# Pre-norm attention and RWKV channel mix: v product from split operands, one DVE step moved, token mix in another form

## The chip, the cores and the metric

One core of one Trainium2 chip runs the whole program. The metric is the device time of one execution in microseconds, as the median of the runs shown. A second source is one profiled execution, whose instructions carry start times and durations. Engines are named as in the profile: PE is the matmul engine and PEld its weight loads, DVE the vector engine, ACT the activation engine, POOL the GpSimd engine, SP the engine that issues the DMAs.

## What is computed

The input x has 32 sequences of 512 tokens with 256 features, all float32. The reference, cut to what matters:

```python
xn = layernorm(x)
q, k = rmsnorm(xn @ wq.T + bq, qn), rmsnorm(xn @ wk.T + bk, kn)   # 16 heads of 16, clipped to +-1e4
v = xn @ wv.T + bv
x = x + softmax(mask(q @ k.T / 4)) @ v @ wo.T + bo                 # causal, window of 64 tokens
xn = layernorm(x)
x_prev = concatenate([zeros, xn[:-1]])
xr, xk = mu_r * xn + (1 - mu_r) * x_prev, mu_k * xn + (1 - mu_k) * x_prev
x = x + sigmoid(xr @ Wr.T) * (square(relu(xk @ Wk.T)) @ Wv.T)
```

## The kernel before

The sequences go through a software pipeline. `schedule` calls, for each engine, `body(s, lead, front, attend, ffn)` once for each step of the pipeline. In one body four sequences are in work: `e` = s+2 is normalised and turned (`lead`), `f` = s+1 is projected to q, k and v, and its q and k are normalised and split into three bf16 parts (`front`), `s` does attention (`attend`), and `g` = s-1 does the channel mix (`ffn`). The first three bodies and the last three lack some of these parts; the last two have no `front`, the last has `ffn` alone. The 28 bodies between run in a hardware loop of two bodies. A sequence is 4 tiles of 128 tokens (`TILES`), the 256 features are 2 blocks of 128 (`KT`). Order on each engine is the order in which `body` writes the instructions; engines are coupled only by counting semaphores. SP issues all DMAs, in its own written order.

The parts that the change and the prediction touch:

- **v product.** `project_v` (L935) multiplies a tile of `xT` (float32, features on partitions) by `w_v` (float32) through `token_product` (L911): 2 products of 256 columns a tile. The trace shows each float32 product as two weight loads and two matmuls, so four of each per tile. `project_qk` (L917) makes q and k of a tile otherwise: x and the weights are split into a high part and a rest in float32r, `xT_hi`, `xT_lo`, `w_qk_hi`, `w_qk_lo`, and 3 products for each of the 2 feature blocks, of 512 columns, are added up on top of a bias matmul. On PE a body begins with `project_qk(0)` and `project_v(0)`; the other three tiles stand among the first scores (`scores_a`), at `QK_AT` and `V_AT`.
- **x, turned.** `transposes` (L905) writes x of `e` to `bank_t`; ACT copies it to `xT` (L600) and, rounded to float32r, to `xT_hi` (L604); POOL subtracts the two for `xT_lo` (L422). This ends a body. The next body's `project_qk(0)` waits for `xT_lo`.
- **LN2.** At the top of a body DVE waits for POOL's `rstd2` (L431), writes the four tiles `xn2` (`normalise`, L662, in the memory of `kact`), then runs `clip(f, 0)` (L671), which evicts the first q/k tile, then the row maxima of the scores (`maximum`, L692). PE turns `xn2` after the fourth `scores_a` (L907), ACT copies it to `x2T` (L538), which has one column of zeros ahead of the 512 tokens, so that `x2T[:, k, 0:L]` is the shifted input.
- **Token mix.** For each of the four pairs (xk and xr, two feature blocks; counter `c`), ACT writes (1 - mu) times the shifted input (L484) and mu times the input (L491, into `rest`, whose memory is shared with the q/k split), POOL adds them (`mix`, L355). For xk, ACT then rounds to `xk_hi` (L500) and POOL subtracts for `xk_lo` (L360). `ffn_k` on PE (L1039) waits for `xk_lo`. ACT has `v_and_squares(f, 1)` between pairs 1 and 2. POOL's `output` (L386) of the same sequence group ends the body before it, and waits for `xn2`.
- **Squares.** `squares` (L464) on ACT squares a tile of q and k, reading it with a step of 8 elements (features are stored as `g r h`) and writing it contiguously as `g h r`; DVE sums groups of 16 (`sum_squares`, L680). The last one stands between the two parts of the negated row maxima that ACT makes (L555, L561). After them DVE makes a third (L840), SP loads all three into `q_st` (L283), and `scores_b(s, 0)` (L990) waits for them.

## Time and profile before

| what | value |
|---|---|
| median of 3 runs | 1751.65 us (1749.53 to 1755.63) |
| the profiled execution, its own time | 1751.31 us |
| its span, first to last instruction | 1749.5 us |
| busy: PE | 1660.7 us, 95% |
| busy: PEld | 1220.1 us, 70% |
| busy: DVE | 1278.2 us, 73% |
| busy: ACT | 1172.1 us, 67% |
| busy: POOL | 885.0 us, 51% |
| mean granted PE clock | 0.984 of 2.4 GHz |

The last two columns of a group's row in the profile are its total busy time and the mean duration of one instruction. Matmuls overlap in their records: the duration of one holds its latency, and the pace of a run of them is the distance between starts. A stretch `xN` in the timeline is N instructions merged, with the start of the first and the time to the end of the last.

### The profile page before, as it was taken

Reading aid. Unit: us, or ns where it says so; the run is one execution under the profiler, and the core shown is the slowest. Engines: PE = TensorE matmul, PEld = TensorE weight load, DVE = VectorE, ACT = ScalarE, POOL = GpSimd, SP = SyncE. Lnnn points to the kernel's source line nnn. Section 1 sums busy time; section 2 is a strip of 40 time slices with the busy share of each in tenths; the row PEclk is TensorE's granted clock in tenths of the full one; section 3 lists DMA queues with packets and bytes.
Section 4 is the critical chain, followed back from the end, with each engine's and each line's share of the span. In section 5 each row is a group of like instructions: output and inputs, shape, how many; then the busy total and the mean of one; then the engine's idle time right before and its main releaser. Section 6 shows DMA issues by size and latency. Waiting matters only on the chain.

```text
span 1749.5 us, 59028 instructions
## 1 busy us (share of the span) xinstructions
PE 1660.7 (95%) x22405; PEld 1220.1 (70%) x22405; DVE 1278.2 (73%) x2969; ACT 1172.1 (67%) x2209; POOL 885.0 (51%) x828
## 2 busy tenths in 40 slices
PE   1589999999999999999999999999999999999985
PEld 1457777777777777777777777777777777777664
DVE  3677777777777777777777778777777787777752
ACT  0457766667767666777666687766677776667743
POOL 5234546455555545555555555555555546455333
PEclk9799999999999999999999999999999999999997
DMA  2322234333223433323443323344332334433220
GB/s 66 95 74 70 80 102 110 104 94 91 81 80 107 110 99 99 86 78 84 111 110 99 99 74 85 90 111 111 96 90 79 87 96 110 111 87 95 63 67 25
DMA packets 265072, 157.70 MB, mean 90 GB/s; under 512 B 16034, under 2 KB 264611, under 8 KB 264868
## 3 DMA queue, kind: packets, MB, share of 16 engines
q1 hardware_dynamic: 264868, 154.47, 32.8%
q8 instruction: 190, 3.11, 0.8%
q14 instruction: 14, 0.11, 0.0%
HBM read 35.40 MB, written 16.78 MB: 30 GB/s over the span
## 4 chain that ended last, share of the span: by engine, by line
PE 93%; POOL 2%; DVE 2%; issue 1%; ACT 1%; DMA 0%; SPq 0%; POOLq 0%; DVEq 0%; ACTq 0%
PE bank_p L914 20%; PE bank_p L930 10%; PE bank_o L1016 10%; PE bank_s L990 9%; PE bank_s L996 7%; PE bank_o L914 7%; PE bank_t L1039 5%; PE bank_s L966 4%; PE bank_o L974 4%; PE bank_t L907 4%; PE bank_t L1032 4%; PE bank_s L974 3%; PE bank_o L966 3%; PE bank_p L903 2%; PE bank_s L1093 1%
## 5 line engine op out<-in xcount | busy, mean ns | idle before, releaser
L584 ACT ACTIVATE prob<-bank_s 128x512 f32<-128x512 f32 x512 | 305.1, 596 | 123.0 <-PE bank_s L996 119.8
L996 PEld LDWEIGHTS bank_s<-q_st,k_st 99*128 99x128 bf16 (+1 forms) x4096 | 188.5, 100 | 80.6 <-issue 27.7
L996 PE MATMUL bank_s<-q_st,k_st 99*128 99x64 bf16 (+1 forms) x4096 | 207.2, 194 | 0.0
L379 POOL TENSOR_TENSOR parts<-rest,parts 128x512 bf16<-128x512 f32 x128 | 150.6, 1177 | 105.1 <-ACT parts L524 105.1
L990 PE MATMUL bank_s<-mask_b,ident_b 128*128 128x512 bf16 x512 | 199.6, 390 | 4.3 <-DMA q_st<-neg_p 4.3
L453 ACT ACTIVATE v_own<-bank_p 128x256 f32<-128x256 f32 x128 | 48.4, 378 | 217.9 <-PE bank_p L914 217.1
L692 DVE TENSOR_REDUCE smax<-bank_s 128x4 f32<-128x512 f32 x256 | 166.3, 681 | 20.2 <-PE bank_s L974 20.2
L692 DVE TENSOR_REDUCE smax<-bank_o 128x4 f32<-128x512 f32 x256 | 166.3, 681 | 18.4 <-PE bank_o L974 18.4
L464 ACT ACTIVATE sq<-qk 128x512 f32<-128x512 f32 x128 | 152.1, 1188 | 7.9 <-DVE qk L671 6.4
L409 POOL TENSOR_SCALAR rstd<-mv 128x4 f32<-128x4 f32 x32 | 7.4, 230 | 294.9 <-DVE mv L658 294.9
L369 POOL TENSOR_SCALAR x_in<-x_in,mv,rstd 128x256 f32<-128x256 f32 x128 | 155.9, 1225 | 0.2 <-POOL rstd L411 0.2
L422 POOL TENSOR_TENSOR xT_lo<-xT,xT_hi 128x512 fp32r<-128x512 f32 x64 | 81.1, 1269 | 134.8 <-ACT xT_hi L604 134.8
L914 PE MATMUL bank_p<-w_v,xT 128*128 128x256 f32 x512 | 139.2, 394 | 0.3 <-issue 0.3
L355 POOL TENSOR_TENSOR xr<-xr,rest 128x512 f32<-128x512 f32 x64 | 81.5, 1273 | 106.4 <-ACT rest L491 106.4
L706 DVE STREAM_TRANSPOSE o_tok<-bank_o 128x512 f32<-128x512 f32 x128 | 90.3, 706 | 58.5 <-PE bank_o L1016 58.5
L930 PE MATMUL bank_p<-w_qk_hi,xT_hi 128*128 128x512 f32 x256 | 127.1, 496 | 0.0
L386 POOL TENSOR_TENSOR x<-x,gate 128x256 f32<-128x256 f32 x128 | 89.4, 728 | 59.9 <-DVE kact L662 47.9
L680 DVE TENSOR_REDUCE rms_v<-sq 128x32 f32<-128x512 f32 x128 | 87.1, 680 | 36.8 <-ACT sq L464 36.8
L749 DVE SCALAR_TENSOR_TENSOR rest<-bank_t,qk_scale,parts 128x256 f32<-128x256 f32 x128 | 60.6, 473 | 71.5 <-ACT parts L520 70.7
L974 PEld LDWEIGHTS bank_o<-k_st,q_st 96*64 96x64 bf16 x2048 | 95.3, 110 | 21.4
L730 DVE TENSOR_TENSOR x<-x,bank_p 128x256 f32<-128x256 f32 x96 | 40.0, 417 | 95.8 <-PE bank_p L914 95.8
L671 DVE TENSOR_SCALAR qk<-bank_p 128x512 f32<-128x512 f32 x128 | 87.9, 686 | 29.6 <-PE bank_p L930 24.1
(132 smaller groups left out, 4452.6 us busy)
## 6 DMA issues: line engine op xcount, KB each, us to landing
q_st<-parts SPq DMA_DIRECT2D x384, 128.0 KB, 2.5
k_st<-parts SPq DMA_DIRECT2D x384, 128.0 KB, 2.5
x_in<-x SPq DMA_DIRECT2D x32, 512.0 KB, 3.9
x<-x SPq DMA_DIRECT2D x32, 512.0 KB, 3.5
out<-x SPq DMA_DIRECT2D x32, 512.0 KB, 2.9
q_st<-neg_p SPq DMA_DIRECT2D x96, 16.0 KB, 2.1
xT<-wqkT SPq DMA_DIRECT2D x1, 512.0 KB
w_v<-wvT SPq DMA_DIRECT2D x1, 256.0 KB
```

The lines of the kernel that those rows point to most:

```text
L369: nc.gpsimd.tensor_scalar(x_in[:, t, :], x_in[:, t, :], mv1[:, t, 0:1], rstd1[:, t:t + 1], ALU.subtract, ALU.mult).then_inc(xn1_ready, 1)
L379: nc.gpsimd.tensor_tensor(parts[:, 2, :, P * t:P * t + P], rest[t % 2][:, :, :], parts[:, 1, :, P * t:P * t + P], ALU.subtract).then_inc(p ...
L464: nc.scalar.activation(sq[t % 2][:, :].rearrange("p (g h r) -> p g h r", r=HD, h=GROUP), qk[:, t, :].rearrange("p (g r h) -> p g h r", r=H ...
L584: nc.scalar.activation(prob[n % 3][:, :, :].rearrange("p h q -> p (h q)"), bank_s[n % 2][:, :], ACT.Exp).then_inc(prob_ready, 1)
L692: nc.vector.tensor_reduce(smax[:, t, 4 * c:4 * c + 4], bank_a[n % 4][:, :].rearrange("p (h k) -> p h k", h=4), AX.X, ALU.max).then_inc(max ...
L914: last = nc.tensor.matmul(dst, lhs(k), w[:, k, :], start=(first and k == 0), stop=(k == KT - 1))
L930: last = nc.tensor.matmul(bank_p[0][:, :], x_half[:, k, P * t:P * t + P], w_half[:, k, :], start=False, stop=(k == KT - 1 and x_half is xT ...
L966: nc.tensor.matmul(dst[rows, :], ident_b[:, rows], mask_a[min(t, 1)][:, :, :].rearrange("p h k -> p (h k)"), start=True, stop=False, skip_ ...
L974: last = nc.tensor.matmul(dst[WINDOW * half:WINDOW * half + WINDOW, P * (j + 1) - (hi - lo):P * (j + 1)], q[0:STACK, h, WINDOW * i:hi], k[ ...
L990: nc.tensor.matmul(dst[:, :], ident_b[:, :], mask_b[min(i, 1)][:, :, :].rearrange("p h q -> p (h q)"), start=True, stop=False, skip_group_ ...
L996: last = nc.tensor.matmul(dst[P - (hi - lo):P, WINDOW * j:WINDOW * j + WINDOW], k[0:ROWS, h, lo:hi], q[0:ROWS, h, WINDOW * i:hi], start=Fa ...
L1016: last = nc.tensor.matmul(cells[:, quad // 2, quad % 2, 2 * (i % 2):2 * (i % 2) + 2, :], v[:, t, h, :], prob[n % 3][:, j, :], start=True, ...
```

## The change

Four edits. (1) `w_v` is split at the start into `w_v_hi` and `w_v_lo` in float32r, and `project_v` makes six products a tile from `xT_hi` and `xT_lo`, as `project_qk` does. The buffer `xT` is gone: ACT writes turned x of `e` into `x2T`, POOL reads it there for `xT_lo`; ACT's waits protect the two uses of `x2T` from each other, and PE waits for `xT_lo` where it waited for `xT_hi`. (2) `clip(f, 0)` stands ahead of LN2's wait and `normalise` on DVE. (3) `squares` reads contiguously and writes with a step of 16 elements. (4) The mix is shifted input plus mu times a difference: POOL forms the difference of input and shifted input once for each feature block (`delta`, two more POOL instructions a sequence), ACT multiplies it by mu for each pair (one instruction instead of two), POOL adds the shifted input.

```diff
@@ buffers
-        w_v = sb("w_v", [P, KT, D])
+        w_v_hi = sb("w_v_hi", [P, KT, D], FP32R)
+        w_v_lo = sb("w_v_lo", [P, KT, D], FP32R)
-        one_minus_mu = sb("one_minus_mu", [P, 2, KT])
-        xT = sb("xT", [P, KT, L])
-        x2_mu = [r[:, :, :].rearrange("p b n -> p (b n)") for r in rest]
+        x2_delta = [r[:, :, :].rearrange("p b n -> p (b n)") for r in rest]
-        w_qk, w_k = xT, xr[:, :, 0:D]
+        w_qk, w_k, w_v = x2T[:, :, 0:L], xr[:, :, 0:D], xr[:, :, D:2 * D]
@@ POOL
+            def delta(s, g, k, attend):
+                pool.wait_ge(x2T_ready, g.after(KT, k + 1))
+                if k == 0:
+                    pool.wait_ge(part2_ready, (s if attend else g).after(TILES, TILES))
+                nc.gpsimd.tensor_tensor(x2_delta[k], x2T[:, k, 1:L + 1], x2T[:, k, 0:L], ALU.subtract)\
+                    .then_inc(delta_ready, 1)
             def mix(g, c):
...
-                nc.gpsimd.tensor_tensor(xm, xm, x2_mu[c % 2], ALU.add).then_inc(mixed, 1)
+                nc.gpsimd.tensor_tensor(xm, xm, x2T[:, k, 0:L], ALU.add).then_inc(mixed, 1)
...
                 if ffn:
+                    delta(s, g, 0, attend)
+                    delta(s, g, 1, attend)
                     mix(g, 0)
...
@@ ACT squares
-                nc.scalar.activation(sq[t % 2][:, :].rearrange("p (g h r) -> p g h r", r=HD, h=GROUP),
-                                     qk[:, t, :].rearrange("p (g r h) -> p g h r", r=HD, h=GROUP),
+                nc.scalar.activation(sq[t % 2][:, :].rearrange("p (g h r) -> p g r h", r=HD, h=GROUP),
+                                     qk[:, t, :].rearrange("p (g r h) -> p g r h", r=HD, h=GROUP),
@@ ACT halves
-                nc.scalar.activation((xr, xk)[which][:, k, :], x2T[:, k, 0:L], ACT.Copy,
-                                     scale=one_minus_mu[:, which, k:k + 1])
-                if c == 0:
-                    act.wait_ge(part2_ready, (s if attend else g).after(TILES, TILES))
-                if past(count := g.after(2 * KT, c - 1)):
-                    act.wait_ge(mixed, count)
-                nc.scalar.activation(x2_mu[c % 2], x2T[:, k, 1:L + 1], ACT.Copy,
+                act.wait_ge(delta_ready, g.after(KT, k + 1))
+                nc.scalar.activation((xr, xk)[which][:, k, :], x2_delta[k], ACT.Copy,
                                      scale=mu_col[:, which, k:k + 1]).then_inc(halves_ready, 1)
@@ ACT copy of xn2, turned
-                                act.wait_ge(halves_ready, count)
+                                act.wait_ge(mixed, count)
+                            if front:
+                                act.wait_ge(xT_lo_ready, f.after(KT, KT))
@@ ACT copies of x, turned
                             if past(count := e.after(TILES, 0)):
+                                act.wait_ge(qk_done, count)
                                 act.wait_ge(v_done, count)
-                        nc.scalar.activation(xT[:, k, :], bank_t[k][:, :], ACT.Copy).then_inc(xT_ready, 1)
...
+                            if ffn:
+                                act.wait_ge(mixed, g.after(2 * KT, 2 * KT))
+                        nc.scalar.activation(x2T[:, k, 1:L + 1], bank_t[k][:, :], ACT.Copy)
@@ DVE start
-            const(nc.vector.tensor_scalar(one_minus_mu[:, :, :], mu_col[:, :, :], -1.0, 1.0, ALU.mult, ALU.add))
-            for w, w_hi, w_lo in ((w_qk, w_qk_hi, w_qk_lo), (w_k, w_k_hi, w_k_lo)):
+            for w, w_hi, w_lo in ((w_qk, w_qk_hi, w_qk_lo), (w_k, w_k_hi, w_k_lo), (w_v, w_v_hi, w_v_lo)):
@@ DVE body
+                if front:
+                    clip(f, 0)
                 if ffn:
                     dve.wait_ge(ln2_rstd, g.after(1, 1))
...
                     normalise(xn2, x1[g.parity], mv2, rstd2, xn2_ready)
-                if front:
-                    clip(f, 0)
@@ PE project_v
-                token_product(bank_p[1][:, 0:D], lambda k: xT[:, k, P * t:P * t + P], w_v, True, v_done)
+                for k in range(KT):
+                    for x_half, w_half in ((xT_hi, w_v_hi), (xT_hi, w_v_lo), (xT_lo, w_v_hi)):
+                        last = nc.tensor.matmul(
+                            bank_p[1][:, 0:D], x_half[:, k, P * t:P * t + P], w_half[:, k, :],
+                            start=(k == 0 and x_half is xT_hi and w_half is w_v_hi),
+                            stop=(k == KT - 1 and x_half is xT_lo))
+                last.then_inc(v_done, 1)
@@ PE body, at the turn of xn2 and ahead of scores_b
-                            pe.wait_ge(xT_hi_ready, f.after(KT, KT))
+                            pe.wait_ge(xT_lo_ready, f.after(KT, KT))
```

## Rows read from the trace of the kernel before

**Rows 1.** Busy time in a stage: us, each engine's busy us (count), PEclk, DMA.
```profile
160.00:1640.00 1480.00, 1478.89 (x20238) 1088.20 (x20237) 1131.76 (x2650) 1053.38 (x1988) 789.28 (x725) 1.00 0.35 95
```

**Rows 2.** Groups by line and form, PE: total us, mean ns, idle before.
```profile
L914 PE MATMUL bank_p<-w_v,xT 128*128 128x256 f32 x512 | 139.2, 394 | 0.3 <-issue 0.3
```

**Rows 3.** Timeline of PE in one body: start us, us to the end.
```profile
802.41 1.09 PE L907 MATMUL bank_t<-ident,kact 128*128 128x128 f32 x8
...
811.06 0.40 PE L930 MATMUL bank_p<-w_qk_hi,xT_lo 128*128 128x512 f32 x1
811.39 0.41 PE L966 MATMUL bank_o<-mask_a,ident_b 128*64 128x512 bf16 x2
...
812.84 1.13 PE L914 MATMUL bank_p<-w_v,xT 128*128 128x256 f32 x4
813.90 0.41 PE L966 MATMUL bank_o<-mask_a,ident_b 128*64 128x512 bf16 x2
...
815.36 0.39 PE L930 MATMUL bank_p<-w_qk_lo,xT_hi 128*128 128x512 f32 x1
815.59 0.39 PE L930 MATMUL bank_p<-w_qk_hi,xT_lo 128*128 128x512 f32 x1
```

**Rows 4.** Timeline of PE's weight loads, the same v product.
```profile
812.84 0.73 PEld L914 LDWEIGHTS bank_p<-w_v,xT 128*128 128x128 f32 x4
```

**Rows 5.** Timeline of PE in the last body, where the granted clock is half.
```profile
1732.27 0.63 PE L1039 MATMUL bank_t<-xk_lo,w_k_hi 128*128 128x512 f32 x1
1732.70 0.63 PE L1039 MATMUL bank_t<-xk_hi,w_k_hi 128*128 128x512 f32 x1
```

**Rows 6.** Timeline of POOL, the mix of the same body.
```profile
801.59 2.79 POOL L386 TENSOR_TENSOR x<-x,gate 128x256 f32<-128x256 f32 x4 [1.61 <-DVE kact L662]
805.92 2.49 POOL L355 TENSOR_TENSOR gate<-gate,rest 128x512 f32<-128x512 f32 x2 [1.55 <-ACT rest L491]
...
815.56 1.29 POOL L360 TENSOR_TENSOR xk_lo<-gate,xk_hi 128x512 fp32r<-128x512 f32 x1
```

**Rows 7.** Timeline of ACT, the same body.
```profile
809.39 1.17 ACT L464 ACTIVATE sq<-qk 128x512 f32<-128x512 f32 x1
810.45 0.72 ACT L484 ACTIVATE xr<-x2T,one_minus_mu 128x512 f32<-128x512 f32 x1
811.07 0.72 ACT L491 ACTIVATE rest<-x2T,mu_col 128x512 f32<-128x512 f32 x1
...
819.76 0.38 ACT L454 ACTIVATE v_mix<-bank_p 64x256 f32<-64x256 f32 x1
```

**Rows 8.** Timeline of PE, the same body, at its waits on other engines.
```profile
817.64 0.59 PE L1039 MATMUL bank_t<-xk_hi,w_k_hi 128*128 128x512 f32 x1
...
820.60 1.89 PE L914 MATMUL bank_p<-w_r,xr 128*128 128x256 f32 x8
...
823.19 0.38 PE L990 MATMUL bank_s<-mask_b,ident_b 128*128 128x512 bf16 x1
```

**Rows 9.** Timeline of DVE, the third part of the row maxima.
```profile
819.67 0.68 DVE L840 TENSOR_TENSOR neg_p<-neg_rest,neg_p 16x512 bf16<-16x512 f32 x1
```

**Rows 10.** DMA issues of the page: count, KB, median us to landing.
```profile
q_st<-neg_p SPq DMA_DIRECT2D x96, 16.0 KB, 2.1
```

**Rows 11.** Timeline of DVE at the top of the next body.
```profile
851.25 1.38 DVE L662 TENSOR_SCALAR kact<-x,mv,rstd 128x256 f32<-128x256 f32 x4 [0.81 <-POOL rstd L431]
852.55 0.68 DVE L671 TENSOR_SCALAR qk<-bank_p 128x512 f32<-128x512 f32 x1
```

**Rows 12.** Timeline of PE at the top of the next body.
```profile
850.84 0.40 PE L930 MATMUL bank_p<-w_qk_hi,xT_lo 128*128 128x512 f32 x1
...
853.92 1.09 PE L907 MATMUL bank_t<-ident,kact 128*128 128x128 f32 x8
```

**Rows 13.** Timeline of all engines at the start.
```profile
16.97 0.17 DVE L633 TENSOR_SCALAR one_minus_mu<-mu_col 128x4 f32<-128x4 f32 x1
...
20.90 0.43 DVE L640 CAST w_k_hi<-xr 128x512 fp32r<-128x512 f32 x1
21.36 0.69 DVE L641 TENSOR_TENSOR w_k_lo<-xr,w_k_hi 128x512 fp32r<-128x512 f32 x1
...
23.07 0.37 PE L903 MATMUL bank_p<-bias_p,ones_rows 65*128 65x256 bf16 x1 [23.07 <-DVE x2T L648]
```

**Rows 14.** Who waited for whom: PE on POOL, us in total, times, longest.
```profile
PE bank_t L1039 <- POOL xk_lo L360: 12.0, 2, 10.4
```

**Rows 15.** Timeline of POOL in the last body.
```profile
1723.82 2.49 POOL L355 TENSOR_TENSOR gate<-gate,rest 128x512 f32<-128x512 f32 x2 [1.50 <-ACT rest L491]
```

More of the change, by code:

```diff
@@ L185, in build @@
             "bo_ready", "mixed", "kvr_ready", "o_turned", "o_inverse", "o_normed", "oT_ready", "x1_ready")
-        xT_ready, sq_ready, v_ready, part0_ready, part1_ready, neg0_ready, neg1_ready = sems(
-            "xT_ready", "sq_ready", "v_ready", "part0_ready", "part1_ready", "neg0_ready", "neg1_ready")
-        x2T_ready, halves_ready, relu_ready, kact_ready, gate_ready, prob_ready = sems(
-            "x2T_ready", "halves_ready", "relu_ready", "kact_ready", "gate_ready", "prob_ready")
+        sq_ready, v_ready, part0_ready, part1_ready, neg0_ready, neg1_ready = sems(
+            "sq_ready", "v_ready", "part0_ready", "part1_ready", "neg0_ready", "neg1_ready")
+        x2T_ready, delta_ready, halves_ready, relu_ready, kact_ready, gate_ready, prob_ready = sems(
+            "x2T_ready", "delta_ready", "halves_ready", "relu_ready", "kact_ready", "gate_ready", "prob_ready")
         xT_done, qk_done, v_done, qkT_done, a_done, maxT_done, b_done, pv_done, wo_done = sems(
@@ L380, in part_2, with low_xT @@
                                         parts[:, 1, :, P * t:P * t + P], ALU.subtract).then_inc(part2_ready, 1)
+            def low_xT(e, k):
+                pool.wait_ge(xT_hi_ready, e.after(KT, k + 1))
+                nc.gpsimd.tensor_tensor(xT_lo[:, k, :], x2T[:, k, 1:L + 1], xT_hi[:, k, :].bitcast(FP32), ALU.subtract)\
+                    .then_inc(xT_lo_ready, 1)
             def output(g, t):
@@ L418, in body @@
                 if lead:
-                    for k in range(KT):
-                        pool.wait_ge(xT_hi_ready, e.after(KT, k + 1))
-                        nc.gpsimd.tensor_tensor(xT_lo[:, k, :], xT[:, k, :], xT_hi[:, k, :].bitcast(FP32), ALU.subtract)\
-                            .then_inc(xT_lo_ready, 1)
+                    low_xT(e, 0)
+                    low_xT(e, 1)
                 if attend:
@@ L598, in body @@
                             if past(count := e.after(TILES, 0)):
+                                act.wait_ge(qk_done, count)
                                 act.wait_ge(v_done, count)
-                        nc.scalar.activation(xT[:, k, :], bank_t[k][:, :], ACT.Copy).then_inc(xT_ready, 1)
-                        if k == 0:
-                            if past(count := e.after(TILES, 0)):
-                                act.wait_ge(qk_done, count)
+                            if ffn:
+                                act.wait_ge(mixed, g.after(2 * KT, 2 * KT))
+                        nc.scalar.activation(x2T[:, k, 1:L + 1], bank_t[k][:, :], ACT.Copy)
                         nc.scalar.activation(xT_hi[:, k, :], bank_t[k][:, :], ACT.Copy).then_inc(xT_hi_ready, 1)
@@ L1113, in body @@
                         pe.wait_ge(relu_ready, g.after(KT, KT))
-                    pe.wait_ge(xT_hi_ready, f.after(KT, KT))
+                    pe.wait_ge(xT_lo_ready, f.after(KT, KT))
                 for n in range(BANKS):
```

## Prediction

> **What bounds the kernel now.** I read the busy time by stage first. In the 1480 us between the filling and the draining of the pipeline PE is busy for 1478.89 us, at full granted clock, while DVE, ACT and POOL are busy for 76%, 71% and 53% of it [rows 1]. Records of matmuls contain latency, so full busy time alone doesn't prove that no wait is hidden; the list of who waited for whom does: PE's waits on POOL's `xk_lo` are 2 [rows 14], both in the last two bodies, and none of its other matmul groups waited for an engine more often. So between 160 and 1640 us PE is the bound, about 51.3 us a body (1480 us hold 28.8 of them). There only PE's own work counts, until another engine comes late.
>
> **v product.** The change replaces 4 matmul records a tile by 6. Old pace: four records in 1.13 us, of which the last lasts 0.38; the first waits for its load. The loads give the pieces: 0.73 us to the end of the fourth, whose record is 0.19, leaves 0.54 for three distances [rows 4]. With the later two at the matmul pace of 0.215 the first load holds the array's entry for 0.11. And (1.13 - 0.38 - 0.11) / 3 = 0.213; I take 0.215 as the pace of a float32 record of 256 columns, so the four are 4 x 0.215 = 0.86 us. From first start to the next group's start is 1.06 us [rows 3]; the other 0.2 us are the first load and the change to the next kind of tile, and stay.
>
> The new pace p, float32r at 256 columns, isn't in the trace. The bounds from rows:
> - Lower end 0.11: a load of 128 float32 columns takes 0.11 by the above, and 128-column transposes, each with its own load, come every (1.09 - 0.27) / 7 = 0.117, first load included [rows 3]; without that load about 0.11. Also 256 columns at 2.4 GHz are 0.107. Going below is excluded: the columns must stream.
> - Float32r at 512 columns starts every 0.23 us [rows 3], 0.016 more than the 512 / 2.4 GHz = 0.213. At half clock the distance is 0.43, 512 / 1.2 GHz = 0.427 [rows 5], so the extra is not a count of PE clocks. If it scales with columns, p = 0.115; if it is fixed for each matmul, p = 0.107 + 0.016 = 0.123.
> - Upper end 0.139: if load and stream shared one reader, 128 + 512 columns in 0.23 would be the capacity, and 128 + 256 would take 0.139. Against it: the last float32r matmul of a tile, behind which no float32 load follows, still holds the array long: the next kind starts 0.33 after it [rows 3], where behind a float32 matmul it is 0.31 (813.90 less 812.84 + 1.13 - 0.38). The extra belongs to the matmul, not to a load beside it.
>
> I take p = 0.12, between the two nearest readings. Six are 0.72, the gain is 0.14 us a tile. There are 128 tiles, 512 records / 4 [rows 2]; the four of the body that only projects lie among waits and count for nothing: 124 x 0.14 = 17.4 us.
>
> **What may come late in the steady state.** PE arrives earlier by 0.14 (one tile) to 0.56 us (four) within a body. Each of its waits, by one body:
> - `ffn_k` waits for `xk_lo`: ready at 815.56 + 1.29 = 816.85, PE starts at 817.64 [rows 6, 8]: 0.8 us of cover. The chain changes. `output` on POOL now waits for a later `xn2` (by 0.65, below) and ends at 801.59 + 2.79 + 0.65 = 805.0; two `delta` at 1.25 each (2.49 / 2, the mix's price; both read two tiles of 512) end at 807.5; ACT's first two products fit in between. `mix` 0 and 1 end at 810.0. ACT loses an instruction of 0.72 in each pair [rows 7]; its `v_and_squares(f, 1)` is over by 810.45 as now, so pair 2 is there at 811.1 and no longer at 811.8; the remaining four POOL steps of 1.25, back to back, end at 816.1. So POOL's 2.5 us more a body are paid out of its idle time, and `xk_lo` comes 0.7 us earlier, PE 0.56 earlier: the cover is 0.9. Cost nothing. Were it gone, each 0.1 us late would cost 3 us in all.
> - The turn of `xn2`: `clip` now runs first. q/k are there at 850.84 + 0.40 = 851.24, which is when LN2's `rstd` comes too (851.25). `clip` costs 0.60 (its start to the next instruction), so `normalise` ends at 853.3 instead of 852.63; PE turns it at 853.92, 0.14 earlier now [rows 11, 12]. Cover 0.5. The maxima behind both start as before: nothing gained, nothing lost. SP's queue sees no new wait: the store follows `output`, 0.65 later, and what is reloaded behind it is used by POOL only after the mix.
> - PE's waits changed from `xT_hi` to `xT_lo` ask for something that `project_qk(0)` of the same body has already waited for. ACT's new waits before it writes `x2T`: `xT_lo`, which the same `project_qk(0)` has waited for, and at the body's end `mixed`, which comes ahead of `xk_lo`, some 25 us before. Both free.
> - **Squares**, 1.17 us where a copy or scaling of 512 contiguous elements takes 0.72 [rows 7]. Writing with a step of 16 elements isn't in the trace. Ends: 0.6 to 0.7 if stores with a step are free, and a doubling of today's doubling, 2.3, if such stores are dearer than loads. The nearest row is today's own, a stepped load; I take 1.17, unchanged. On PE's path a shorter one gives nothing, since ACT isn't the bound.
>
> **Ends of the pipeline.** DVE's start-up, for which PE waits until 23.07, gains a cast and a subtraction of 512 columns, 0.43 + 0.69 and two gaps of 0.03, and loses 0.17 and its 0.13 gap: +0.9 us [rows 13]. In the last two bodies PE waits for `xk_lo`, so POOL is the path [rows 14]. There POOL waited 1.50 us for ACT ahead of the first `mix` and then did six steps; it now does eight without that wait: 2 x 1.25 - 1.5 = +1.0 each, +2.0 [rows 15].
>
> **Sum**, against the profiled execution's own 1751.3 (0.3 below the median): 1751.3 - 17.4 + 0.9 + 2.0 = 1736.8; I say 1737.
>
> **The rivals.**
> - A. *The pace is shared with the load*, p = 0.139: 124 x (0.860 - 0.834) = 3.2 gained, 2.9 lost: 1751, no difference. At p = 0.143 the six cost what the four did. For it: the unexplained 0.016. Against it: the last matmul of a tile, above.
> - B. *ACT becomes late (the slower side).* If the stepped store is dear, the last `squares` of a tile set delays all behind it on ACT: the second part of the negated maxima, then the copies of v. The copies end at 819.76 + 0.38 = 820.14, and `ffn_r` starts in those banks at 820.60 [rows 7, 8]: cover 0.46, less 0.14 = 0.3. The maxima's third part is issued at 819.67 + 0.68 = 820.35, lands 2.1 later at 822.45, and `scores_b` starts at 823.19 [rows 8 to 10]: cover 0.74, less 0.14 = 0.6. At 2.3 us for a square, 1.1 more, `ffn_r` waits 0.8 us in each of 30 bodies: +24, total 1761. It decides from squares of 1.5 us; from 2.0 the gain is gone. For it: the load with a step costs 0.5 us already. Against it: nothing says that stores are dearer than loads.
> - C. *Loads aren't hidden behind so short a matmul.* If the whole load record, 0.19, had to pass between two matmuls, p = 0.19: 6 x 0.19 = 1.14, +0.28 a tile, 124 x 0.28 = 35: 1789. Against it: the first matmul of a v product streams 0.11 us after its load began, not 0.19, so the rest of the record is latency.
> - D. *A moving operand of four bytes streams at half pace*, p = 0.213: 1.28 for 0.86, +0.42 a tile, 124 x 0.42 = 52, in all 1806. Against it: the 512 columns in 0.23 us. The Trainium skill states this limit: "SBUF — State Buffer", section "A bandwidth-pool intuition that's wrong (but worth ruling out)", gives the moving operand's read path 2 bytes a cycle and partition at 2.4 GHz. By it float32r at 512 columns would take 0.43; the trace has 0.23, and the measurement decides. The same page, section "Who interferes with whom", gives PE's weight loads a read port of their own, which speaks against A; the rows above agree.
> - E. The change does all this, but one of the covers is shorter than the single body shows, and some bodies wait 0.1 to 0.3 us: 3 to 9 us of the gain go, 1739 to 1745.
>
> **How the numbers follow.** Forecast with p from 0.11 to 0.125: 124 x 0.20 = 24.8 to 124 x 0.11 = 13.6, so 1729 to 1741, chance 0.70. A 0.11, B 0.05, C 0.05, D 0.02, E 0.07. The range must leave out no more than 0.2: from 1728 (lower end of p, start-up slightly better with quicker squares) to 1751, which takes in E and A. What a measurement of this kernel can tell from no change is about 0.3%, 5.3 us. Faster by more: forecast and E, 0.77, the latter's end at 1746. Within: A, and a small part of B, 0.12. Slower: the rest of B, C, D, 0.11.
>
> **What would show it.** In the profile after: starts of the six float32r matmuls of v every 0.12 us, and about 0.92 us from the first start to the next group's instead of 1.06; a body of 50.7 us instead of 51.3; PE still without waits on other engines between 160 and 1640 us; POOL's busy time up by 64 x 1.25 = 80 us, ACT's down by 128 x 0.72 = 92 us; the end of the start-up 0.9 us later, PE's waits for `xk_lo` in the last two bodies each 1 us longer. A distance of 0.139 or more makes the forecast wrong by A, C or D; PE idle ahead of L914 `w_r` or L990 by B; PE idle ahead of the turn of `kact` or of L1039 shows a step on the covers wrong.

## Result and profile after

The kernel after takes 1731.76 us (median of 4 runs, 1730.8 to 1735.3) beside 1751.21 us for the kernel before: a ratio of 0.9889, interval 0.9866 to 0.9912. Its profiled execution took 1731.6 us with a span of 1729.8, 19.7 us less than the profiled one of before. I had said 1737.

First the page's busy times, then the stretch between filling and draining, with the columns of [rows 1].

```profile
PE 1640.7 (95%) x22661; PEld 1228.0 (71%) x22661; DVE 1276.8 (74%) x2970; ACT 1074.4 (62%) x2081; POOL 931.1 (54%) x892
```

```profile
160.00:1620.00 1460.00, 1459.30 (x20471) 1094.03 (x20468) 1128.13 (x2646) 963.48 (x1872) 831.05 (x783) 1.00 0.36 96
```

PE is still the bound, 1459.30 of 1460 us. Against [rows 1] ACT's share fell from 71% to 66% and POOL's rose from 53% to 57%. A body (one bias matmul of a body's top to the next) takes 50.58 and 50.68 us in turn, before 51.21 and 51.31.

The timeline of PE at one v product answers to [rows 3]:

```profile
804.91 0.39 PE L952 MATMUL bank_p<-w_v_hi,xT_hi 128*128 128x256 f32 x1
805.14 0.28 PE L952 MATMUL bank_p<-w_v_lo,xT_hi 128*128 128x256 f32 x1
805.26 0.28 PE L952 MATMUL bank_p<-w_v_hi,xT_lo 128*128 128x256 f32 x1
805.38 0.28 PE L952 MATMUL bank_p<-w_v_hi,xT_hi 128*128 128x256 f32 x1
805.50 0.28 PE L952 MATMUL bank_p<-w_v_lo,xT_hi 128*128 128x256 f32 x1
805.61 0.28 PE L952 MATMUL bank_p<-w_v_hi,xT_lo 128*128 128x256 f32 x1
805.82 0.41 PE L980 MATMUL bank_o<-mask_a,ident_b 128*64 128x512 bf16 x2
```

The starts stand 0.11 to 0.12 us apart behind the second, and 0.117 in the mean of all steady bodies. From first start to the next group it is 0.91 us, where [rows 3] have 1.06.

Groups of ACT and POOL by form (total, mean ns, idle before), for [rows 6, 7]:

```profile
L477 ACT ACTIVATE sq<-qk 128x512 f32<-128x512 f32 x128 | 138.9, 1085 | 1.4 <-DVE qk L679 1.4
...
L355 POOL TENSOR_TENSOR rest<-x2T 128x512 f32<-128x512 f32 x64 | 65.3, 1042 | 4.8 <-ACT x2T L547 4.8
L363 POOL TENSOR_TENSOR xr<-xr,x2T 128x512 f32<-128x512 f32 x64 | 76.2, 1190 | 55.0 <-ACT xr L498 55.0
L393 POOL TENSOR_TENSOR xT_lo<-x2T,xT_hi 128x512 fp32r<-128x512 f32 x64 | 75.4, 1180 | 134.9 <-ACT xT_hi L613 134.9
```

Every POOL operation of the mix was to cost 1.25 us. The difference costs 1.04, the additions and `xT_lo` 1.19 and 1.18 in the mean. The squares cost 1.09 in the mean, where those before cost 1.19 (the single one of [rows 7], which I had taken, 1.17). So POOL's busy time rose by 46 us, from 885.0 to 931.1, where I had said 80, and ACT's fell by 98, from 1172.1 to 1074.4, where I had said 92.

Who waited for whom, PE, for [rows 14]:

```profile
PE bank_t L1053 <- POOL xk_lo L368: 12.3, 2, 10.6
```

The timeline of the body before the last, POOL then PE:

```profile
1656.96 2.03 POOL L355 TENSOR_TENSOR rest<-x2T 128x512 f32<-128x512 f32 x2
1658.95 2.32 POOL L363 TENSOR_TENSOR gate<-gate,x2T 128x512 f32<-128x512 f32 x2
1661.23 1.27 POOL L363 TENSOR_TENSOR xr<-xr,x2T 128x512 f32<-128x512 f32 x1
1662.46 1.26 POOL L368 TENSOR_TENSOR xk_lo<-gate,xk_hi 128x512 fp32r<-128x512 f32 x1
1663.68 1.09 POOL L363 TENSOR_TENSOR xr<-xr,x2T 128x512 f32<-128x512 f32 x1
1664.72 1.26 POOL L368 TENSOR_TENSOR xk_lo<-gate,xk_hi 128x512 fp32r<-128x512 f32 x1
...
1666.04 0.52 PE L1053 MATMUL bank_t<-xk_hi,w_k_hi 128*128 128x512 f32 x1 [1.69 <-POOL xk_lo L368]
```

The eight steps run back to back in 9.0 us from 1656.96; PE's wait at their end is 1.69 us. Before, the same two places and one more read:

```profile
1647.72 0.66 PE L1032 MATMUL bank_t<-ident,qk 128*128 128x128 f32 x4 [0.84 <-DVE qk L852]
...
1685.82 0.57 PE L1039 MATMUL bank_t<-xk_hi,w_k_hi 128*128 128x512 f32 x1 [1.60 <-POOL xk_lo L360]
...
1731.25 0.79 PE L1039 MATMUL bank_t<-xk_hi,w_k_hi 128*128 128x512 f32 x1 [10.45 <-POOL xk_lo L360]
```

### The profile page after: what moved, and what is told of

It is laid out like the page before. It is cut to its first block, busy times and chain, and to the rows that moved or that the text cites. A ratio compares the mean times of both kernels' runs of the same rounds, so it can differ in the third digit from the quotient of the medians.

```text
span 1729.8 us, 59588 instructions
## 1 busy us (share of the span) xinstructions
PE 1640.7 (95%) x22661; PEld 1228.0 (71%) x22661; DVE 1276.8 (74%) x2970; ACT 1074.4 (62%) x2081; POOL 931.1 (54%) x892
## 4 chain that ended last, share of the span: by engine, by line
PE 93%; POOL 3%; DVE 2%; issue 1%; DMA 1%; ACT 1%; SPq 0%; POOLq 0%; DVEq 0%; ACTq 0%
PE bank_p L922 13%; PE bank_o L1030 10%; PE bank_p L938 10%; PE bank_s L1004 9%; PE bank_s L1010 7%; PE bank_o L922 7%; PE bank_p L952 6%; PE bank_t L1053 5%; PE bank_s L980 4%; PE bank_o L988 4%; PE bank_t L915 4%; PE bank_t L1046 4%; PE bank_o L980 3%; PE bank_s L988 3%; PE bank_p L911 2%
## 5 line engine op out<-in xcount | busy, mean ns | idle before, releaser
L393 POOL TENSOR_TENSOR xT_lo<-x2T,xT_hi 128x512 fp32r<-128x512 f32 x64 | 75.4, 1180 | 134.9 <-ACT xT_hi L613 134.9
L477 ACT ACTIVATE sq<-qk 128x512 f32<-128x512 f32 x128 | 138.9, 1085 | 1.4 <-DVE qk L679 1.4
L980 PE MATMUL bank_o<-mask_a,ident_b 128*64 128x512 bf16 x512 | 108.1, 389 | 0.0
L988 PE MATMUL bank_o<-k_st,q_st 96*64 96x128 bf16 (+1 forms) x2048 | 107.8, 215 | 0.0
L1030 PE MATMUL bank_o<-prob,v_mix 128*17 128x64 f32 x4096 | 107.4, 223 | 0.0
```

Source lines behind the costliest of these rows:

```text
L477: nc.scalar.activation(sq[t % 2][:, :].rearrange("p (g h r) -> p g r h", r=HD, h=GROUP), qk[:, t, :].rearrange("p (g r h) -> p g r h", r=H ...
L980: nc.tensor.matmul(dst[rows, :], ident_b[:, rows], mask_a[min(t, 1)][:, :, :].rearrange("p h k -> p (h k)"), start=True, stop=False, skip_ ...
L988: last = nc.tensor.matmul(dst[WINDOW * half:WINDOW * half + WINDOW, P * (j + 1) - (hi - lo):P * (j + 1)], q[0:STACK, h, WINDOW * i:hi], k[ ...
L1030: last = nc.tensor.matmul(cells[:, quad // 2, quad % 2, 2 * (i % 2):2 * (i % 2) + 2, :], v[:, t, h, :], prob[n % 3][:, j, :], start=True, ...
```

## Experiments

**1. v from parts alone**, added to the kernel before.

```diff
-        w_v = sb("w_v", [P, KT, D])
+        w_v_hi = sb("w_v_hi", [P, KT, D], FP32R)
+        w_v_lo = sb("w_v_lo", [P, KT, D], FP32R)
...
-                token_product(bank_p[1][:, 0:D], lambda k: xT[:, k, P * t:P * t + P], w_v, True, v_done)
+                for k in range(KT):
+                    for x_half, w_half in ((xT_hi, w_v_hi), (xT_hi, w_v_lo), (xT_lo, w_v_hi)):
```

> Before, with the v product from parts and nothing else of the change (xT stays beside xT_hi and xT_lo). Theory: the whole steady gain is PE's own work for v, and every other wait keeps its cover without the other three edits. Then a body in the middle takes 50.65 us (before 51.29, after 50.65), PE waits for no engine there, and the total is about 1732 to 1733: the start-up is 1.1 us longer than before's, the last two bodies are as before. Rival: the other edits are needed, since PE comes 0.56 us earlier to xk_lo, whose cover was 0.8, and to the last copies of v. Then PE waits for xk_lo or at L914 w_r in the middle, a body takes 50.8 or more, and the total is 1737 or more.

Measured: 1745.65 us (1736.37 to 1757.27, 10 runs), ratio 0.9953 (0.9929 to 0.9978). Bodies of 50.66 and 50.77 us stand among others of 52.3 to 53.1. The timeline shows what is new in these, and the list of waits how often:

```profile
286.24 0.41 DVE L759 SCALAR_TENSOR_TENSOR gate<-gate,bank_p 128x256 f32<-128x256 f32 x1
...
287.73 0.39 PE L904 MATMUL bank_p<-bias_p,ones_rows 65*128 65x512 bf16 x1 [2.18 <-issue]
...
288.70 0.63 PE L931 MATMUL bank_p<-w_qk_hi,xT_hi 128*128 128x512 f32 x1
```

```profile
PE bank_p L904 <- issue: 9.6, 5, 2.3
...
PE bank_p L904 <- DVE gate L759: 4.1, 2, 2.1
```

PE stands still for 2.18 us ahead of the bias matmul at the top of the loop's body, with nothing to wait for that the profile knows. Where `gate` is named as the releaser, it isn't the cause: it had ended about 1 us before PE went on (here at 286.65, with PE at 287.73), and in the turns without a wait PE begins the same matmul 1.2 us before `gate` has ended. So the gain in PE's work was there, and a new wait took more than half of it back. The steps below look for that wait.

**2. All but v** (clip ahead, squares with a step, the new mix), v in float32.

```diff
-                nc.gpsimd.tensor_tensor(xm, xm, x2_mu[c % 2], ALU.add).then_inc(mixed, 1)
+                nc.gpsimd.tensor_tensor(xm, xm, x2T[:, k, 0:L], ALU.add).then_inc(mixed, 1)
...
+                    clip(f, 0)
```

> Before, with the three other edits (clip first, squares written with a step, the mix from a difference) and the v product in float32 as it was. Theory: PE is the bound, so a body stays at 51.29 us although ACT's busy time falls by some 98 us and POOL's rises by some 50; total 1750 to 1752, no difference. Squares take 1.08 us in place of 1.19. Rival: part of the measured gain of 19 us comes from the shorter work of ACT; then a body is under 51.2 and the total under 1748.

Measured: 1752.24 us (10 runs), ratio 1.0006 (0.9997 to 1.0016): with v in float32 the rest changes nothing.

**3. Rows of `x2T` of 514 elements**, for POOL's durations.

```diff
-        x2T = sb("x2T", [P, KT, L + 1])
+        x2T = sb("x2T", [P, KT, L + 2])
```

> After, with rows of x2T 514 elements apart instead of 513. In after a mix on POOL takes 1.18 us for the first pair merged, and single ones 1.27 and 1.09, the median of the difference is 1.04. Theory: POOL's time for an operation on two tiles hangs on the addresses of its two inputs against each other: an odd number of elements apart is quick. Then all four mixes take 1.27 (both rows start alike with the other input), both xT_lo take 1.09 (they read from column 1), the difference stays at 1.04 (its inputs are one element apart in any case), and POOL's busy time rises by some 6 us in the mixes and falls by some 6 in xT_lo. Rival: what DVE does beside it sets the time, or that both inputs lie in one tile; then the mixes and xT_lo keep 1.09 and 1.27 as now. The total is after's, 1731 to 1733, by either, but the last two bodies are up to 0.4 us longer in the first case.

Measured: 1734.08 us, and POOL's groups as they were: difference 1041 ns, additions 1190 and 1186, `xT_lo` 1180. I had expected all four additions at 1.27 and `xT_lo` at 1.09. The distance of the rows isn't what sets them; the miss leaves their cause open. One wait of 1.6 us at the top of a body appears.

**4. `w_f` from parts too**, a further version: `kact` is rounded by DVE, its low part formed by POOL, six products replace four.

```diff
-                token_product(kv_bank[t][:, 0:D], lambda k: kact[:, k, P * t:P * t + P], w_f, True, kv_done)
+                for k in range(KT):
+                    for x_half, w_half in ((kact_hi, w_f_hi), (kact_hi, w_f_lo), (kact_lo, w_f_hi)):
```

> After, with the second product of the channel mix (kact times w_f) made from float32r parts too: DVE rounds kact in its idle time after the first q/k split, POOL subtracts after its second and fourth third-part step, PE does six products of 256 columns a tile instead of four records. Theory: 0.16 us a tile as for v, 0.63 a body, so 50.0 us a body; start-up 0.7 longer, the last body 3 us longer (nothing hides DVE and POOL there): 1716 to 1718. Rival: one of the covers is gone (the exp chain, POOL's third parts, xT_lo) and a body takes 50.3 or more: total 1725 or more.

Measured: 1717.52 us (1716.36 to 1718.22), ratio 0.9802 (0.9785 to 0.9818), bodies of 50.11 and 50.21 us. It is faster than both kernels. The gain is 0.47 us a body where v gave 0.63, and I had expected 50.0. The difference is idle time: ahead of the first bias matmul of 28 steady bodies the records leave PE idle for 0.08 to 0.29 us, 4.1 us in all, put down to `issue`; what holds it there isn't known.

**5. v, clip and squares; 6. v and the mix.** Each is experiment 1 and a part of the rest, to find which part keeps the wait of 2 us away.

```diff
+                if front:
+                    clip(f, 0)
...
-                     qk[:, t, :].rearrange("p (g r h) -> p g h r", r=HD, h=GROUP),
+                     qk[:, t, :].rearrange("p (g r h) -> p g r h", r=HD, h=GROUP),
```

> The kernel before with v from parts, the clip moved ahead of LN2's normalising and the squares written with a step; the token mix stays as it was and x turned keeps its own tile. v from parts alone lost about 8 us of its gain in waits of 2.2 us at the top of a body, in front of PE's bias matmul, which the profile puts down to no engine (issue); they are missing from the kernel after. Theory: these waits are fetches of instructions that come late, and they hang on where ScalarE's and POOL's work lies against the loop's end, so the mix (two more POOL steps, two fewer of ScalarE) took them away, and not the order of DVE; then this kernel still has waits of 2 us in some bodies and a median near 1745 us. Rival: the clip, which feeds the LN2 of the same moment on DVE, or the shape of the squares took them away; then this kernel has bodies of 50.65 us throughout and a median of 1732 us, like the kernel after.

> The kernel before with v from parts and the new token mix; the clip stays behind the normalising, the squares are written as before, x turned keeps its own tile and its own subtraction at the same place. Theory (the mix removed the waits of 2.2 us in front of the bias matmul that v from parts alone had): bodies of 50.65 us throughout, median near 1732 us, narrow spread. Rival (clip or squares removed them): still some bodies of 52 to 53 us and a median near 1745 us.

Measured: 1761.09 us (1754.34 to 1766.67, 8 runs), ratio 1.0061 (1.0041 to 1.0081), and 1771.23 us (1769.73 to 1776.05, 4 runs), ratio 1.0126 (1.0105 to 1.0147). Both theories fell: neither part removes the wait, with either there are more. Two kernels whose every part saves or costs nothing on PE are slower than the kernel before. The waits of PE, of 5 and then of 6:

```profile
PE bank_p L904 <- DVE gate L759: 11.8, 7, 1.9
PE bank_p L904 <- issue: 10.3, 5, 2.8
```

```profile
PE bank_p L907 <- issue: 18.1, 8, 2.6
...
PE bank_p L907 <- DVE gate L762: 7.8, 4, 2.0
```

The wait also costs more than itself. Behind one of them, 6 has this row of busy time by stage (columns of [rows 1]):

```profile
287.20:290.20 3.00, 3.00 (x12) 2.39 (x13) 1.39 (x4) 0.00 (x0) 2.23 (x4) 0.50 0.10 33
```

PE works at half its clock there, after it had stood for 2 us, and this body takes 52.2 us. Behind the wait at 391 us the clock stayed full, and the body took 51.0.

**7. Four products of v**: those with `w_v_lo` left out.

```diff
-                    for x_half, w_half in ((xT_hi, w_v_hi), (xT_hi, w_v_lo), (xT_lo, w_v_hi)):
+                    for x_half, w_half in ((xT_hi, w_v_hi), (xT_lo, w_v_hi)):
```

> The kernel after, where the two products of v with the low part of its weight are left out: 4 float32r matmuls of 256 columns a tile instead of 6. Theory (each such matmul holds PE for 0.118 us, and PE is still the bound): 2 x 0.118 = 0.236 us a tile, 0.94 a body, so bodies of 49.7 us and 124 x 0.236 = 29 us less, about 1702 us, if the covers of the token mix and the maxima still hold at 0.9 us earlier. Rival: another engine's chain (POOL to xk_lo, or the turned xn2) has less cover than the prediction's reading of one body gave; then PE waits for it and the kernel stays above 1706 us.

Measured: 1705.70 us, bodies of 49.67 and 49.80: 0.9 us less a body, 0.225 a tile, 0.113 for each product. The total is 4 us above the 1702 expected: ten jumps of the loop have 0.21 us of idle time at `issue`, and PE waits once for 2.8 us, also at `issue`, behind the loop's last turn. No wait for another engine arises in the steady bodies though PE comes another 0.9 us earlier, and PE stays the bound.

**8. Each square twice**: a spare one ahead of it, into a tile that nothing reads.

```diff
+                nc.scalar.activation(spare[:, :].rearrange("p (g h r) -> p g r h", r=HD, h=GROUP),
+                                     qk[:, t, :].rearrange("p (g r h) -> p g r h", r=HD, h=GROUP),
+                                     ACT.Square).then_inc(spare_ready, 1)
```

> The kernel after, where ScalarE writes the squares of each tile a second time into a spare tile that nothing reads: 1.09 us more in front of each. It measures rival B of the prediction, squares dearer by 1.1 us. Theory of the prediction: about 0.3 us of cover, so PE waits for the copies of v ahead of w_r (and POOL's or DVE's part of the maxima may add) 0.8 us in each of 30 bodies, +24 us, 1756 us. Rival: ScalarE takes the extra up in its idle time (62% busy) and the time stays within 5 us of the kernel after, 1732 us; or the chain is longer than one copy and it costs over 1.1 us a body, 1766 us or more.

Measured: 1810.11 us. The waits and one body's timeline:

```profile
PE bank_p L929 <- ACT v_mix L469: 30.3, 30, 1.0
PE bank_p L918 <- issue: 27.6, 12, 2.9
```

```profile
314.73 1.12 ACT L481 ACTIVATE spare<-qk 128x512 f32<-128x512 f32 x1 [0.58 <-DVE qk L686]
315.65 1.09 ACT L484 ACTIVATE sq<-qk 128x512 f32<-128x512 f32 x1
...
317.43 0.38 ACT L469 ACTIVATE v_mix<-bank_p 64x256 f32<-64x256 f32 x1
...
317.95 1.32 PE L929 MATMUL bank_p<-w_r,xr 128*128 128x256 f32 x5 [1.01 <-ACT v_mix L469]
```

Rival B's mechanism is at work: `w_r` waits for the last copy of v in 30 bodies. Its cover is read from the same place in the kernel after, from v's last product to `w_r`:

```profile
758.23 0.36 PE L952 MATMUL bank_p<-w_v_hi,xT_hi 128*128 128x256 f32 x1
759.09 1.09 ACT L477 ACTIVATE sq<-qk 128x512 f32<-128x512 f32 x1
...
760.89 0.38 ACT L467 ACTIVATE v_mix<-bank_p 64x256 f32<-64x256 f32 x1
...
761.82 1.46 PE L922 MATMUL bank_p<-w_r,xr 128*128 128x256 f32 x6
```

There the last copy ends 3.04 us behind the start of the v product, here 4.61 (that product starts at 313.20), so the copies are late by 1.57 us and not by one square's time. A spare square costs 0.92 us from start to start; the other 0.65 come from the third tile's spare, which holds up DVE's sum of its squares and with it DVE's `clip` of the fourth tile, for which ACT waits at 314.73. `w_r` starts 3.59 and 4.75 us behind, 1.16 later. So 0.4 us of the delay were covered, a little more than the 0.3 of the prediction; what the prediction lacked is that dearer squares delay the copies twice. Undisturbed bodies take 51.9 us, 1.24 more: 30 x 1.24 = 37 us of the 78, where I had expected 24 in all. The other 41 I put down to the waits at the top of the body, 12 of them here with 29 us of idle time.

**The place of the loop.** Those waits stand at one spot, behind the jump back of the loop over pairs of bodies (closed with `hint_back_edge=True` in `schedule`), and the page shows instructions arriving by a queue of their own, in packets of 16 KB (experiment 1: 203 packets, 3.33 MB). The Trainium skill, "Runtime: NRT & Kernel Launch", section "Instruction fetch mechanics", gives blocks of 16 KiB or 256 instructions, fetched in sequence, and a stall at a taken branch whose target is in none that is held. The packets' size agrees with the trace, and so does their number: a turn of the loop, 2903 instructions of PE by the trace's records before and 2935 after, brings 12 or 13. In the compiled programs of PE I counted where the instruction that jumps back stands, modulo 256 (after: the 5899th, so 11; the traces record 33 instructions fewer and agree within two in every kernel), and beside it how often PE waited 0.9 us or longer for its first bias matmul in the 13 jumps of the profiled execution:

```
kernel                           place  waits   us
before                             187      0   1751.2
2, all but v                       187      0   1752.2
7, four products                   187      0   1705.7
4, w_f from parts                   59      0   1717.5
after                               11      0   1731.8
3, rows of 514                      11      1   1734.1
1, v alone                          11      6   1745.7
5, v, clip, squares                 11     11   1761.1
6, v, mix                           11     11   1771.2
8, squares twice                    11     12   1810.1
```

All waits are at place 11. The two more products a tile are a load and a matmul each, 16 instructions in every copy of the body with a projection, and five such copies stand ahead of the jump: two at the start, one full body, and the two of the loop. That is 80 instructions (the trace records 5866 of PE ahead of its first jump, before 5786), and so it moved the jump from 187 to 11. Two other readings fall by kernels of the table. A turn that needs 13 packets instead of 12 isn't enough, for 4 has 13 and no wait. Nor is it the place of the loop's top: by the same count it is 149 or 181 in the kernels with waits and between the two, 165, in 4, which has none. The next four runs test whether the place of the jump matters. They move PE's loop and nothing else, or little:

```diff
             pe.wait_ge(consts_loaded, 16 * CONSTS)
+            for _ in range(160):
+                pe.wait_ge(pool_consts, 1)
```

The 160 waits are 80 instructions ahead of the first matmul.

**9. Experiment 6, moved to place 91.**

> The kernel with v from parts and the new mix (1771 us, with waits of 2 us in front of the bias matmul after the loop's jump back), and 160 waits on a semaphore that is long there, ahead of PE's whole program; they compute nothing and PE stands still at that point until 23 us anyway. They make 80 instructions, so that PE's loop moves by 80 places in memory. Theory: in all kernels with such waits (v alone, v with clip and squares, v with the mix, squares twice) the jump back is instruction 5899 of PE's compiled program, 11 places behind a multiple of 256; in those without any (before, before with the rest, four products, w_f from parts) it is 187 or 59 places behind one. The profile shows instructions coming in packets of 16 KB, and the jump's target must be fetched too: where the jump comes right after the start of a packet, the two follow each other and the target comes late. With the jump 91 places behind, no wait is left: bodies of 50.65 us, 1732 us. Rival: it is the timing of the other engines and their own fetches; then the waits stay, near 1771 us.

Measured: 1734.87 us (1734.46 to 1735.21), ratio 0.9898 (0.9882 to 0.9915), 36 us less than unmoved. No wait at a body's top is left; bodies of 50.58 and 50.7 us. Its first full body begins at 131.94, 2 us later than after's 129.98, which is most of what it is slower than after; the bodies are as quick.

**10. The kernel before, moved to place 11.**

> The kernel before, unchanged but for the same 160 waits ahead of PE's program, which move its jump back from place 187 to place 11 of a packet. Theory (the place of the jump decides whether its target comes late): waits of about 2 us appear in front of the bias matmul in some of the 14 turns of the loop, bodies of 52.7 to 54 us among those of 51.3 us, and the time is 1755 to 1775 us with a wide spread. Rival (other engines' timing, or the new code of the v product itself): no such waits, 1751 us.

Measured: 1795.17 us (1792.03 to 1799.45), ratio 1.0243 (1.0222 to 1.0265). The waits are at all 13 jumps, and some 4 us on there is often a second one, at L968. One place in the timeline, and the list:

```profile
397.99 0.39 PE L905 MATMUL bank_p<-bias_p,ones_rows 65*128 65x512 bf16 x1 [2.08 <-DVE gate L758]
```

```profile
PE bank_p L905 <- issue: 43.4, 9, 26.3
...
PE bank_p L905 <- DVE gate L758: 11.4, 6, 2.1
PE bank_s L968 <- issue: 10.0, 11, 1.6
```

(26.3 of the first row is the start-up.) The 160 waits had moved the first full body by 3.8 us; the other 38 us are 3 us for each jump: 28 us of idle time at its top, 2.1 for each, and the 10.0 us at L968. Code that computes what it computed before costs 42 us by where it lies.

**11. v alone, moved to place 91.**

> The kernel with v from parts alone (1746 us) and the same 160 waits, jump back at place 91. Theory: no waits of 2 us, bodies of 50.65 to 50.75 us, so the v product alone is worth what the whole change is, 1732 us or 1 to 3 us more for the longer wait on the mix in the last two bodies. Rival: something else in the change (mix or clip) brings a part of the gain, and this one stays above 1737 us.

Measured: 1737.22 us (1735.31 to 1737.60), ratio 0.9908 (0.9892 to 0.9925), bodies of 50.66 and 50.78 us, no wait at the top. It is 2.4 us slower than 9, which has the mix and the same place: 0.08 us a body. It opens at `w_r`, which starts in the banks that the copies of v empty. One body of 11, then one of 9:

```profile
765.52 1.59 PEld L917 LDWEIGHTS bank_p<-w_r,xr 128*128 128x128 f32 x8 [0.22 <-issue]
765.58 1.95 PE L917 MATMUL bank_p<-w_r,xr 128*128 128x256 f32 x8
```

```profile
762.99 1.70 PEld L920 LDWEIGHTS bank_p<-w_r,xr 128*128 128x128 f32 x8
763.20 1.89 PE L920 MATMUL bank_p<-w_r,xr 128*128 128x256 f32 x8
```

The first load stands 0.06 us ahead of its matmul instead of 0.21, and the second matmul comes 0.06 later behind the first. Over 24 steady bodies the last copy of v ends 0.16 us before `w_r` in the median, hardly more than the 0.14 of experiment 8, where PE waits for it each time; in 9 it is 0.35, in the kernel after 0.55 and before 0.46. So with v alone PE comes 0.6 us earlier to `w_r` than before and the copies only 0.3, and the cover is gone.

**12. v in products of 128 columns**, twelve a tile (its sums of v differ from the reference's; only the pace is read), with 120 waits that hold the jump at place 55.

```diff
+                        for c in (0, P):
                             last = nc.tensor.matmul(
-                                bank_p[1][:, 0:D], x_half[:, k, P * t:P * t + P], w_half[:, k, :],
+                                bank_p[1][:, c:c + P], x_half[:, k, P * t:P * t + P], w_half[:, k, c:c + P],
```

> The kernel after with each v product of 256 columns written as two of 128 columns of the weight, 12 matmuls a tile, and 120 waits ahead of PE's program that keep the jump back clear of a packet's start (place 55). It measures how close two matmuls with a load each can stand (rival C of the prediction). Theory: 128 columns take 128 / 2.4 GHz = 0.053 us, and the load of the next tile is the floor, 0.107 to 0.12 us as the transposes show; so v takes 12 x 0.11 = 1.3 us instead of 0.71, +0.6 us a tile, 2.4 us a body, 1731 + 124 x 0.6 = 1806 us. Rival: loads hide so well that the distance falls to 0.06 us and the time stays at 1732 us.

Measured: 1805.75 us, where 1806 was expected. The timeline merges pairs:

```profile
350.64 0.39 PE L955 MATMUL bank_p<-w_v_hi,xT_lo 128*128 128x128 f32 x2
350.86 0.39 PE L955 MATMUL bank_p<-w_v_hi,xT_hi 128*128 128x128 f32 x2
351.09 0.39 PE L955 MATMUL bank_p<-w_v_lo,xT_hi 128*128 128x128 f32 x2
```

A pair takes 0.22 to 0.23, a product 0.112 us. Half the columns save next to nothing, 0.112 for 0.117. The load of 128 columns, at 0.11 by the prediction's reading, would explain that floor; another fixed cost of a matmul isn't excluded.

## Why the prediction held, and where its terms missed

- **PE the bound between 160 and 1640 us, no new wait there:** right. The list of waits of the kernel after has none there, and experiment 7 drives PE 0.9 us further with none on another engine.
- **v, p = 0.12, 0.14 us a tile:** the mechanism was right, the term too small. From the first full body's bias matmul (129.85 before, 129.98 after) to that of the last but two (1618.63, 1600.62) 29 bodies went by and 18.14 us were gained: 0.156 a tile, where the prediction had 0.14 and so 16.2 us. The pace is 0.117, and 0.86 - 6 x 0.117 is 0.158. Of its two readings, scaling with the columns (0.115) was nearer than the fixed extra (0.123). Experiment 12 adds that half the columns come every 0.112, so a narrower product would hardly have been quicker.
- **Tiles among waits count for nothing:** wrong in part. The start-up was 0.98 us longer (24.05 for 23.07 until PE's first matmul), as forecast with 0.9. By 129.98 only 0.13 of that was left: the first two bodies with projections gave 0.85 back.
- **Last two bodies, +2.0 us:** this step failed. Its price was eight POOL steps at 1.25; they took 1.04 to 1.27, and from `output` to the end of `xk_lo` 8.98 us passed, beside 8.89 before. PE's `ffn_k` came 19.78 us earlier in the one and 19.71 in the other. Most of the step from 18.01 to 19.78 isn't the change's doing in these two bodies: 0.6 us are the four v tiles of the body ahead of them, and two idle times of PE before are missing after, 0.84 at 1647.72, in which it waited for DVE, and 0.35 at 1621.19, put down to `issue`. (DVE itself had stood for 2.5 us with no releaser.)
- **The sum by measured terms:** + 0.98 - 0.85 - 18.14 - 1.77 (body before the last) + 0.07 = -19.7, the profiled difference. The forecast had + 0.9 - 17.4 + 2.0 = -14.5.
- **The covers:** the changed chain of `xk_lo` and the moved clip cost nothing, as said. For the copies of v the prediction took one body's 0.46 and off it only the 0.14 of a single tile. In the kernel after the cover is there (0.4, by experiment 8), but only since ACT's work ahead of the copies became less; with v alone it is gone (experiment 11), and that costs some 2 us in all. So the mix isn't without effect, as I had it: without it v alone gives 1737.2 in experiment 11 and with it 1734.9 in 9. For the neg rows, 0.6, no steady wait arose in any run: their third part ends 2.83 us before `scores_b` before, 2.59 in 11 and 2.91 after. Isolated ones exist, two of 0.8 us together in 9.
- **Squares, 1.17 unchanged:** 1.09. Nothing depended on it. Rival B is a true mechanism that the real duration did not reach, and its price was too low: it counted the delay of one square, where two act.
- **A, C, D:** excluded by the pace, as the prediction's test of 0.139 said. E didn't come about in this kernel, though v alone in experiment 11 shows it.
- **What no rival named:** the place of the jump. The edit of v moved it from 187 to 11, where seven kernels were measured and six have the waits; the kernel after had none in its profile, and its four runs lie within 4.5 us, which leaves room for one or two waits at 3 us each. On this ground the forecast might as well have met 1746 or 1771. It held for a reason that it didn't know of.

**What stays open:** why the kernel after is spared at place 11. The records of the instruction packets tell spared jumps from stalled ones without exception. In the seven kernels at place 11 there are 91 jumps. In the 54 with a wait no packet starts in the 7 us ahead of the record of the jump, and one starts 0.6 to 2.0 us behind it; in the 37 without, a packet starts 1.4 to 3.2 us ahead of it. At places 55 and 59 it starts 2.5 to 3.9 us ahead, at 91 3.8 to 5.0, at 187 over 5. So place 11 leaves the least time, and there the packet comes in time or not; what decides that in a turn I can't tell. That moving the loop brings the waits and takes them away is shown, three times; that the late packet is the reason fits every jump, but no run varies it by itself.

## To carry to other kernels

Where PE is busy without a gap, a float32 product of 256 columns written as six float32r ones saved 0.156 us of 1.06 here, and the same edit on the next product (`w_f`) gave another 14 us. When a variant in a hardware loop comes out slower or more scattered than its parts allow, look for idle time at the top of the loop that is put down to `issue`, or to a releaser that in other turns ends later than PE goes on, and shift the loop by some instructions before you judge the variant: experiment 6 went from 1771 to 1735 us that way. An experiment that undoes half a change moves code too, so compare variants at the same safe place.

## What the hardware showed unexpectedly

- A program of 1751 us takes 1795 when 80 instructions of nothing ahead of its loop move the jump back to 11 instructions behind a multiple of 256; each jump then costs some 3 us, 2.1 of it idle at the jump and most of the rest in a second wait some 4 us on. In experiment 6 the granted clock also fell to 0.50 behind one such wait.
- Such a jump stalls where the next instruction packet starts only 0.6 to 2.0 us behind it, and doesn't where it starts 1.4 us or more ahead; 91 jumps of seven kernels show no other case.
- Float32r products of 256 and of 128 columns, each with its own load, start every 0.117 and 0.112 us.
- POOL's operation on two tiles of 512 float32 elements takes 1.04, 1.09 or 1.27 us, for a reason that stays open: 1.04 where both inputs lie in one tile, one element apart; the single additions of k = 0 take 1.27 and those of k = 1 1.09 (1661.23 and 1663.68 above). Changing the rows' distance by an element changed none of it.
